# Fused attention block on eight cores: the third and fourth query chunks change places in the order of visits

## The diff under test

The chunks are visited in the order 0, 1, 3, 2. Cells 8 to 11 are now those of the fourth chunk (16 blocks each), and cells 12 to 15 those of the third (12 blocks each). Query buffers, their clearing and their loads go by visit instead of by chunk; the keys of the third and the fourth chunk are both loaded ahead of the fourth chunk's cells. The rule that lets `order()` take maxima ahead of their cell now leaves out the chunk that is visited last instead of the fourth. The arithmetic is the same.

```diff
--- before.py
+++ after.py
@@ -928,7 +928,9 @@
     LOADS = SHARE * len(Q_HALVES)
     PAIR = QH // SHARE
     LOWEST = -3.0e38
-    cells = [(c, n) for c in range(CPB) for n in range(NQ)]
+    ORDER = (0, 1, 3, 2)
+    visit = ORDER.index
+    cells = [(c, n) for c in ORDER for n in range(NQ)]
     NG = len(cells)
     blocks = [(g, j) for g, (c, _) in enumerate(cells) for j in range(TPC * (c + 1))]
     first_block = [blocks.index((g, 0)) for g in range(NG)] + [len(blocks)]
@@ -1006,7 +1008,7 @@
         goal = list(ready)
         for g in range(1, NG - 1):
             c, n = cells[g]
-            goal[g] += int(LEAD * n / NQ * (ready[g + 1] - ready[g])) if c + 1 < CPB else 0
+            goal[g] += int(LEAD * n / NQ * (ready[g + 1] - ready[g])) if visit(c) + 1 < CPB else 0
         plan, w = [], 0
         for b, (g, j) in enumerate(blocks):
             columns = [work(cells[g][0], i) for i in range(TPC * (cells[g][0] + 1))]
@@ -1098,11 +1100,13 @@
         with nc.Block() as block:
             @block.sync
             def _(sp):
-                def load(c):
+                def load_keys(c):
                     sp.wait_ge(k_cleared[c], 1)
                     load_halves(sp, kst[c], K_HALVES, scr.k, c, k_loaded[c])
-                    sp.wait_ge(q_cleared[c], 1 if c < BUFS else SHARE)
-                    load_halves(sp, qst[c % BUFS], Q_HALVES, scr.q, c, q_loaded[c])
+
+                def load_queries(v):
+                    sp.wait_ge(q_cleared[v], 1 if v < BUFS else SHARE)
+                    load_halves(sp, qst[v % BUFS], Q_HALVES, scr.q, ORDER[v], q_loaded[v])
 
 
                 def rows(g):
@@ -1111,7 +1115,7 @@
                     for e in range(SHARE):
                         for i in range(HALVES):
                             row, head = HROWS * e + SH + i, PAIR * n
-                            sp.dma_start(qst[c % BUFS][row:row + 1, head:head + PAIR, :
+                            sp.dma_start(qst[visit(c) % BUFS][row:row + 1, head:head + PAIR, :
                                                        ].rearrange("o a (i t) -> o (a i) t", t=P),
                                          mrow[g % 2][COLS // SHARE * e:COLS // SHARE * (e + 1), i, :]
                                          ).then_inc(m_loaded[g], 16)
@@ -1120,7 +1124,8 @@
                     rows(g)
                     if g == 1:
                         first.wait_stores(sp)
-                        load(1)
+                        load_keys(ORDER[1])
+                        load_queries(1)
                     if g == NQ * OWN_CHUNK + 2:
 
                         for i in range(2):
@@ -1130,11 +1135,13 @@
                     if g == NQ * (CPB - 1) + 1:
 
                         b = EARLIER_BUFS - 1
-                        assert (CPB - 2) % BUFS == 0
                         sp.wait_ge(pv_done, START + first_block[NQ * (CPB - 1)])
                         earlier[b].load(sp, EarlierInputs.TILES * b)
-                    if n == 1 and 0 < c < CPB - 1:
-                        load(c + 1)
+                    if n == 1 and 0 < visit(c) < CPB - 1:
+                        v = visit(c) + 1
+                        for seg in range(max(ORDER[:v]) + 1, ORDER[v] + 1):
+                            load_keys(seg)
+                        load_queries(v)
                 sp.dma_start(mix.vnext[:, :, :], scr.xn[BEFORE + 1:T + 1, :].rearrange("(i p) c -> p i c", p=P)
                              ).then_inc(mix.vnext_loaded, 16)
                 sp.dma_start(w_proj[:, :, :], ap["w_proj"].rearrange("(k p) n -> p k n", p=P)).then_inc(w_loaded, 16)
@@ -1151,13 +1158,14 @@
                     _, g, unit = peaks[w]
                     c, n = cells[g]
                     if w == first_unit[g] and n == 0:
-                        pe.wait_ge(q_loaded[c], 16 * LOADS)
-                        pe.wait_ge(k_loaded[c], 16 * LOADS)
+                        pe.wait_ge(q_loaded[visit(c)], 16 * LOADS)
+                        for seg in range(c + 1):
+                            pe.wait_ge(k_loaded[seg], 16 * LOADS)
                     pe.wait_ge(peak_read, START + w - SLOTS + 1)
                     for i, h, seg, at in unit:
                         wd = width(g, i, seg)
                         last = nc.tensor.matmul(slot[w % SLOTS][:, at:at + wd],
-                                                qst[c % BUFS][rows_of(h), column(n, h), P * i:P * (i + 1)],
+                                                qst[visit(c) % BUFS][rows_of(h), column(n, h), P * i:P * (i + 1)],
                                                 kst[seg][rows_of(h), column(n, h), 0:wd], start=True, stop=True)
                     last.then_inc(peak_scored, 1)
 
@@ -1185,7 +1193,7 @@
                         h = 2 * half + e
                         keys = kst[j // TPC][rows_of(h), column(n, h), P * (j % TPC):P * (j % TPC + 1)]
                         last = nc.tensor.matmul(score[half][:, e, 0:wd], keys,
-                                                qst[c % BUFS][rows_of(h), column(n, h), t0:CH],
+                                                qst[visit(c) % BUFS][rows_of(h), column(n, h), t0:CH],
                                                 start=True, stop=not diag)
                     if diag:
                         for part in range(2):
@@ -1253,18 +1261,18 @@
                 nc.gpsimd.memset(as_pairs(qst[1][:, :, :]), 0.0).then_inc(q_cleared[1], 1)
 
 
-                def hide(c, e):
-                    assert c + BUFS >= OWN_CHUNK
-                    pool.wait_ge(pv_done, START + first_block[NQ * (c + 1)])
+                def hide(v, e):
+                    assert ORDER[v + BUFS] >= OWN_CHUNK
+                    pool.wait_ge(pv_done, START + first_block[NQ * (v + 1)])
                     pool.wait_ge(q_cleared[1], 1)
-                    if c:
-                        pool.wait_ge(q_cleared[c + BUFS - 1], SHARE)
+                    if v:
+                        pool.wait_ge(q_cleared[v + BUFS - 1], SHARE)
                     if e:
-                        pool.wait_ge(q_cleared[c + BUFS], e)
+                        pool.wait_ge(q_cleared[v + BUFS], e)
                     rows = slice(HROWS * e + HIDE_FROM, HROWS * (e + 1))
-                    nc.gpsimd.tensor_copy(as_pairs(qst[c % BUFS][rows, :, :]),
+                    nc.gpsimd.tensor_copy(as_pairs(qst[v % BUFS][rows, :, :]),
                                           first.hide_pair[rows, :].bitcast(FP32).to_broadcast(
-                                              [HROWS // 2, HP * CH // 2])).then_inc(q_cleared[c + BUFS], 1)
+                                              [HROWS // 2, HP * CH // 2])).then_inc(q_cleared[v + BUFS], 1)
 
 
                 def early_error(j):
@@ -1284,10 +1292,11 @@
                         pool.wait_ge(acc_copied, START + g + 1)
                         pool.dma_start(scr.y[n, :, CH * c:CH * (c + 1)], yt[g % 2][:, :]).then_inc(y_stored[g % 2], 16)
 
-                    if n == NQ - 1 and c + BUFS < CPB:
-                        hide(c, 0)
-                    if n == 0 and 0 <= c - 1 < CPB - BUFS:
-                        hide(c - 1, 1)
+                    v = visit(c)
+                    if n == NQ - 1 and v + BUFS < CPB:
+                        hide(v, 0)
+                    if n == 0 and 0 <= v - 1 < CPB - BUFS:
+                        hide(v - 1, 1)
 
             @block.scalar
             def _(act):
```

## What the kernel has to compute

```python
x = L0_attn_x                                   # (4, 2048, 256) float32
xn = layernorm(x)
out = x + attn(xn, W_attn, W_k2, W_proj) + ffn(xn, W_r, W_k, W_v, mu_r, mu_k)

def attn(x, W_attn, W_k2, W_proj):              # 16 heads of 16
    q, k = split(x @ W_attn)                    # v = x
    scores = where(causal, einsum('bhtd,bhsd->bhts', q, k) / 4, -1e9)
    y = einsum('bhts,bhsd->bhtd', softmax(scores), v)
    e = v[:, :, 1:] - y[:, :, :-1]
    k2 = heads(x[:, :-1] @ W_k2)
    qa = -leaky_relu(-q[:, :, 1:] / 4, 0.02)
    ka = sigmoid(0.02 * k2 / 4)
    y2 = einsum('bhts,bhsd->bhtd', tril(einsum('bhtd,bhsd->bhts', qa, ka)), e)
    y2 = concat([0, y2])                        # along the rows
    return merge(y) @ W_proj + merge(y2) @ W_proj
```

## Baseline

| what | value |
|---|---|
| median of three runs | 559.97 us (558.23 to 569.4) |
| the profiled execution's own time | 559.48 us |
| its span on the slowest core (core 2) | 557.8 us |
| spans of all cores | 552.6 to 557.8 us |
| mean granted TensorE clock, all cores | 0.954 to 0.963 |
| TensorE busy | 494.5 us, 89% |
| VectorE busy | 439.7 us, 79% |
| ScalarE busy | 326.1 us, 58% |
| slots of maxima reduced by VectorE, L1347 | 384 times, 239.4 us busy, 7.5 us idle before them |
| the same on the diagonal, L1342 | 256 times, 111.0 us busy |
| exponentials on ScalarE, L1322 | 320 times, 271.3 us busy |

### Its profile

One profiled execution on the slowest core, in us unless ns is written; L12 is line 12 of the kernel. 1 busy time (PEld: TensorE's weight loads), 2 busy tenths in 40 slices (PEclk: granted clock), 3 DMA queues, 4 the chain that ended last, 5 costly groups with the idle time before them and its releaser, 6 DMA issues. The chain is left out here.

```text
span 557.8 us, 10960 instructions; the slowest of 8 cores (552.6 to 557.8 us)
## 1 busy us (share of the span) xinstructions
PE 494.5 (89%) x4108; PEld 197.9 (35%) x4108; DVE 439.7 (79%) x1165; ACT 326.1 (58%) x412; POOL 51.2 (9%) x106
## 2 busy tenths in 40 slices
PE   0969998797899999899999999999899998997997
PEld 0545766132323233222222132322322222434885
DVE  2477282986989999999999999999999995213674
ACT  1165443444546776677676767688687887783000
POOL 1731000200010100030000000000000000211222
PEclk9979999567969999999999999999999999999999
DMA  8326931144101600000704000000200001402001
GB/s 202 99 76 207 209 114 38 39 64 72 40 16 34 107 19 4 19 21 2 114 2 153 0 2 2 2 1 1 79 0 2 2 1 35 137 1 78 12 20 48
DMA packets 29158, 28.88 MB, mean 52 GB/s; under 512 B 3505, under 2 KB 28338, under 8 KB 29106
## 3 DMA queue, kind: packets, MB, share of 16 engines
q1 hardware_dynamic: 26626, 24.26, 17.9%
q10 hardware_dynamic: 1840, 1.84, 1.1%
q0 software_dynamic: 640, 2.10, 1.0%
HBM read 16.52 MB, written 11.54 MB: 50 GB/s over the span
## 5 line engine op out<-in xcount | busy, mean ns | idle before, releaser
L1322 ACT ACTIVATE prob<-score 128x1024 f32<-128x1024 f32 (+3 forms) x320 | 271.3, 895 | 120.5 <-PE score L1194 69.1
L1347 DVE TENSOR_REDUCE pmax<-slot 128x1 f32<-128x512 f32 x384 | 239.4, 682 | 7.5 <-PE slot L1159 7.1
L1159 PE MATMUL slot<-kst,qst 64*128 64x512 f16 (+3 forms) x640 | 188.6, 368 | 25.3 <-DVE pmax L1342 7.2
L1187 PE MATMUL score<-qst,kst 64*128 64x512 f16 (+3 forms) x640 | 151.5, 356 | 2.4 <-ACT prob L1322 2.1
L1210 PE MATMUL acc<-prob,val 128*17 128x512 f32 (+3 forms) x1280 | 151.9, 547 | 0.2 <-ACT yraw L1303 0.2
L1159 PEld LDWEIGHTS slot<-kst,qst 64*128 64x128 f16 x640 | 50.4, 95 | 207.2 <-DVE pmax L1347 126.0
L1342 DVE CUSTOM_DVE_ANT_0 sums<-slot,mask_qk 128x256 bf16<-128x256 f32 (+3 forms) x256 | 111.0, 485 | 5.2 <-PE slot L1159 2.8
L1187 PEld LDWEIGHTS score<-qst,kst 64*128 64x128 f16 x640 | 38.2, 95 | 22.8 <-ACT prob L1322 11.4
L1194 PE MATMUL score<-mask_kq,pick 64*128 64x64 f16 x512 | 44.5, 196 | 0.0
L1194 PEld LDWEIGHTS score<-mask_kq,pick 64*128 64x128 f16 x512 | 34.8, 99 | 11.5 <-issue 1.6
L1210 PEld LDWEIGHTS acc<-prob,val 128*17 128x17 f32 x1280 | 21.6, 96 | 36.3 <-issue 31.7
(11 more groups left out here) (156 smaller groups left out, 358.5 us busy)
## 6 DMA issues: line engine op xcount, KB each, us to landing
kst<-k_scratch SPq DMA_DIRECT2D x24, 128.0 KB, 4.2
qst<-q_scratch SPq DMA_DIRECT2D x24, 128.0 KB, 5.9
x_all<-x_in SPq DMA_DIRECT2D x4, 512.0 KB, 9.7
xn_scratch<-xn SPq DMA_DIRECT2D x4, 512.0 KB, 5.3
q_scratch<-part SPq DMA_DIRECT2D x8, 256.0 KB, 3.3
k_scratch<-part SPq DMA_DIRECT2D x8, 256.0 KB, 2.9
y_scratch<-yt POOLq DMA_DIRECT2D x8, 256.0 KB, 2.3
earlier<-y_scratch SPq DMA_DIRECT2D x3, 512.0 KB, 4.9
```

Source lines behind the costliest of these rows:

```text
L1159: last = nc.tensor.matmul(slot[w % SLOTS][:, at:at + wd], qst[c % BUFS][rows_of(h), column(n, h), P * i:P * (i + 1)], kst[seg][rows_of(h), ...
L1187: last = nc.tensor.matmul(score[half][:, e, 0:wd], keys, qst[c % BUFS][rows_of(h), column(n, h), t0:CH], start=True, stop=not diag)
L1322: nc.scalar.activation(prob[(2 * b + half) % (2 * PROBS)][:, :, 0:wd], score[half][:, :, 0:wd], ACT.Exp, scale=by).then_inc(exp_done, 1)
L1347: last = nc.vector.tensor_reduce(dst, src, AX.X, ALU.max)
```

## Expected

The prediction took VectorE, reading slots of maxima and 99% busy, to set the pace from the second chunk's cells on. Its terms, -7.0 + 9.5 = +2.5 us, led to 562 us, range 556.5 to 566.5.

## Timing with the edit

The edit cost 0.85% of the run time.

The kernel after takes 563.83 us (median of seven runs, 562.59 to 580.53) against 559.97 us before: the ratio is 1.0085, with a 95% interval of 1.0043 to 1.0126. That is slower by 0.9%, about 4.8 us on 560. The medians are 3.9 us apart; the ratio compares the runs without those that a lower clock slowed (580.53 us here, 569.4 us before). The profiled execution's own time is 562.59 us, its span on the slowest core (core 4) 560.9 us.

The account below looks back on a forecast made before the run.

Parts of the forecast that it names:

- The main cause of the measured outcome: Cell 11, last of the fourth chunk: too few maxima beside its 16 blocks, VectorE idles some 9.5 us, a loss.
- The gain in the last cell: Last cell, no maxima beside it: loses four blocks, block 8 to the copy falls from 14.7 to 7.7 us, gain 7.0.
- The length of the starved cell: Cell 11: 16 blocks with 35 entries, 22 us of VectorE, lasts about 31.5 us.
- The loads: Loads of keys three and four together come over a cell before use and cost nothing; early-row loads stay as far ahead.
- The engine behind it: Cell 11: ScalarE's exponentials and copy need 29 us at least; with TensorE's maxima between, about 31.5 us.
- The step that failed: Second-chunk cells: entries missing from cell 11 run there, lengthening them by 0.625 us each, so the sum over the maxima stays.
- The strongest other way: Cell 11 at ScalarE's bare 29 us, last cell gains 8.5 us: near 558.5 us, or 556 with tighter packing; no separate chance.

## Afterwards

### Why the prediction was right, and where it missed

The prediction said 562 us, 2.5 us more than before, from two terms: the last cell gets shorter (-7.0 us), and the last cell of the fourth chunk leaves VectorE idle (+9.5 us). The kernel took 563.83 us, 0.85% or 4.8 us more. Here a cell is the work of four heads on one chunk of queries, and an entry is one slot of maxima, or one turn, that TensorE fills and VectorE reads. All figures of cells are of core 0 where no other core is named.

**The main cause of the measured outcome** is the one it named. In cells 4 to 13 VectorE's maxima set the time, 0.64 us an entry, and reordering removes no entry; apart from 0.8 us of busy time the stretch can only change by VectorE's idle time. With the chunk of 16 blocks ahead of the chunk of 12, the last 16-block cell (cell 11) has just 34 entries beside it. It lasts 31.0 us, VectorE works in 22.5 of them and idles 8.5 us, where the kernel before idles 0.7 us in the same cell. These 7.8 us more eat up the 6.9 us of idle time that the shorter last cells save; the rest of the loss is mostly a low TensorE clock in another cell, told below. That it is this cell was shown by one line: with no maxima taken ahead in the 16-block cells, it had 43 entries instead of 34, VectorE idled 4.4 us there, and the kernel ran level with the one before (ratio 0.9998, 0.9967 to 1.0030). With twice the share of maxima taken ahead it had 24 entries, VectorE idled 13.9 us, and the one run took 572.2 us.

**The gain in the last cell** was sized right. It was to lose four blocks and 7.0 us; the cell went from 32.87 to 25.34 us, 7.5 us.

**The length of the starved cell** was sized right: 31.5 us forecast, 31.0 measured, with VectorE's work put at 22 us and measured at 22.5. The idle time was counted as 9.5 us; the trace shows 8.5, and 0.7 of it was there before, so the term was 1.7 us too large. The count of entries behind it was one too high (60, 44 and 35 where the kernel has 59, 43 and 34), so the pace, read from a cell of 37.54 us in the kernel before, is 37.54 / 59 = 0.64 us an entry and not 0.625; that changes VectorE's work in the cell by 0.3 us.

**The loads** of two chunks' keys together were to cost nothing, and nothing shows: they double the DMA share of the cell in which they run (cell 5, 0.32 to 0.63), and it lasts 18.9 us as before.

**The engine behind it** was named as ScalarE, with TensorE's maxima in between. With half of the exponentials left out in that cell alone it lasted 28.3 us, so ScalarE does limit it, but only by 2.8 us; below that TensorE is shown busy without a gap. Profile rows had shown both as nearly full (30.6 and 28.6 of 31.0 us). By the Trainium skill, page "Perfetto Trace Analysis", section "Identifying the Most-Contended Engine", matmul busy time isn't a good measure of how close TensorE is to its limit, since matmuls are pipelined. The trace agrees: TensorE was shown 99% busy in that cell, and the cell still lost 2.8 us with TensorE's instructions unchanged.

**The step that failed** was that the maxima moved beside the second chunk's cells cost their pace and nothing more. Cell 7, with 46 entries beside 8 blocks, was to take about 29.3 us by that pace; it took 30.8 us, with VectorE idle 3.0 us instead of 0.25. What the prediction left out is TensorE's clock. Two windows of 5 us in cell 7, and one between them:

```profile
225.00:230.00 5.00, 4.92 (x21) 0.91 (x19) 3.82 (x13) 2.05 (x2) 0.26 (x1) 0.50 0.14 52
...
235.00:240.00 5.00, 3.90 (x29) 1.16 (x28) 4.86 (x11) 2.54 (x3) 0.00 (x0) 1.00 0.00 0
245.00:250.00 5.00, 4.83 (x35) 1.46 (x35) 3.59 (x7) 1.19 (x2) 0.00 (x0) 0.66 0.02 5
```

The granted clock is 0.50, the lower of the two levels (1.2 GHz), in the first window, and 0.66 on average in the last; VectorE idles 1.2 and 1.4 us in them, and 0.1 us in the one at full clock. Core 5 of the same run shows the cell without the clock's part:

```profile
222.84:251.24 28.40, 23.34 (x180) 6.76 (x180) 27.76 (x65) 14.20 (x18) 0.54 (x1) 1.00 0.03 10
```

There the granted clock is 1.00 all through cell 7, the cell lasts 28.4 us, 0.62 us an entry, and VectorE idles 0.6 us. So about 2.3 of core 0's 3.0 us came with the low clock and 0.4 with the moved maxima; the pace held. In the four kernels of this case that lay the same work into cells 0 to 7, cell 7 lasted 28.4 us on the two cores that kept the full clock and 29.7 to 31.6 us on the other 30.

What brings the clock down there isn't shown. In the kernel after TensorE had been busy 86% of cell 6, in the kernel before 93%, and the clock was below 1.00 in cell 7 on seven cores of eight after and on one of eight before (0.92, core 1). But core 5 of the kernel after had the same cell 6, 86% busy, and kept the full clock. The Trainium skill, page "TensorE: Matmul & The Clock Gate", section "What's actually happening", says that the clock is gated by how busy TensorE has been lately, not set for good. The trace agrees in that the clock fell and rose again within one cell (0.50, 1.00, 0.66); that TensorE's busy time decided it, no run here shows.

The account on one core: VectorE's idle time grows by 7.8 us in cell 11, 2.7 in cell 7 and 1.3 in the others of cells 4 to 13, and its busy time by 0.8; it idles 6.9 us less in the last two cells. That is 5.7 us, against 4.8 us measured (interval 2.4 to 7.1). So the forecast's nearness owes something to luck. Its two terms, as measured, make 7.8 - 6.9 = 0.9 us, not 2.5; the other 4.8 us (2.7, 1.3 and 0.8) stood in no term.

**The strongest other way** was that cell 11 runs at ScalarE's bare 29 us and that the last cell gains 8.5 us. Neither happened: 31.0 us and 7.5 us. Yet the idea behind the reorder isn't empty. With no maxima taken ahead in the 16-block cells, and those of the first of these cells spread over the four cells ahead of it, the kernel took 0.9963 of the time before (0.9938 to 0.9989).

### What to carry to other kernels

Where one engine's work is laid beside another's, reordering pays or costs mostly through the pacing engine's idle time: go cell by cell, write down both loads, and take the larger. Here a short tail was bought by placing a long stretch of the other engines' work where less of the pacing work is left; and a rule that takes pacing work ahead, which was good for growing cells, takes it from the very cell that lacks it when the sizes fall. Look at such rules again whenever the order changes. And before an idle time is put down to the layout, look at the same cell on a core with another granted clock: cell 7 idled 3.0 us on one core and 0.6 us on another.

### What the runs showed of the hardware

TensorE's granted clock fell to 0.50 for some microseconds (core 0, 225 to 230 us) with TensorE shown 86% busy in the cell ahead. On seven cores of eight it was below 1.00 in that cell; the eighth ran the same instructions at 1.00 and took 2.4 us less than core 0. With the maxima spread over cells 4 to 7 the clock was 0.86 in cell 4 on one core and 1.00 in all four cells on another. And an engine shown busy in 30.60 of a cell's 31.03 us still had 2.8 us to give.
